# A four-layer gated attention and feed-forward stack: work moved off VectorE in one sublayer, kept context in another, filler products in two

## The edit

L1 attention reads the kept transposed context from `m.ct`, and no longer loads, transposes and copies it. Its values and transposed probabilities stand in buffers of 128 rows whose rows past 77 hold zeros, while the product still names whole buffers, now with 128 rows. The value bias is no longer added by a product: GpSimd adds the gated bias to x (softmax rows sum to one). Loops of L1 attention and GpSimd's loop in the L2 feed-forward part are written out. TensorE of L2 and L3 attention gets filler products (bf16, 512 columns, into a PSUM tile that is not yet in use), and L3's wait for the constants moves behind the first of them. In the L2 feed-forward part the normalisation moves from VectorE to GpSimd, the rounding of the hidden part from VectorE to ScalarE, and both clips go, since the scaled values are within 127 in size by their scale.

```diff
@@ -86,6 +86,19 @@
         part(i, turns - 1, False)
     for i in range(lag * (lanes - 1)):
         part(i, turns, False)
+
+
+def unrolled(eng, turns, lanes, places, steps):
+    lag = places // lanes
+    for i in range(places + min(steps), places * (turns + 1) + lag * (lanes - 1)):
+        turn, i = i // places - 1, i % places
+        for l in sorted(range(lanes), key=lambda l: (i - lag * l) % places):
+            place = (i - lag * l) % places
+            own_turn = turn if i >= lag * l else turn - 1
+            if place in steps and 0 <= own_turn < turns:
+                steps[place](own_turn, l)
+            if place - places in steps and 0 <= own_turn + 1 < turns:
+                steps[place - places](own_turn + 1, l)
 
 
 PHASES = range(8)
...
@@ -809,32 +821,26 @@
...
+            v=sb(f"v{l}", [128, D]), mx=sb(f"mx{l}", [S, 1]), neg=sb(f"neg{l}", [S, 1]), p=sb(f"p{l}", [S, SC]),
+            sum=sb(f"sum{l}", [S, 1]), r=sb(f"r{l}", [S, 1]), g=sb(f"g{l}", [S, 1]), pt=sb(f"pt{l}", [128, S]))
             for l in range(LANES)]
         ps = [mem.enter_context(nc.psum_tensor(f"a1_ps{l}", [128, 2, 512], F32)) for l in range(LANES)]
+        out_bias = sb("out_bias", [128, D])
         block = mem.enter_context(nc.Block())
-
-        @block.sync
-        def _(sp):
-            load_context(sp, io, s, lane, c_in, TURNS)
 
         @block.tensor
         def _(pe):
             def inputs(t, l):
                 pe.wait_ge(s.xn, nth(t, l))
-                pe.wait_ge(c_in[l], 16 * t + 16)
-                pe.transpose(ps[l][:, 0, 0:S], lane[l].xn[:], m.ident[:])
-                pe.transpose(ps[l][:, 0, S:S + SC], lane[l].c[:], m.ident[0:SC, 0:SC]).then_inc(s.xt_ps, 1)
+                pe.transpose(ps[l][:, 0, 0:S], lane[l].xn[:], m.ident[:]).then_inc(s.xt_ps, 1)
 
             def project(t, l):
                 pe.wait_ge(s.xt, nth(t, l))
                 pe.matmul(ps[l][:, 1, 0:S], m.wq1[:], lane[l].xt[:], start=True, stop=True)
-                pe.matmul(ps[l][:, 1, S:S + SC], m.wk1[:], lane[l].ct[:], start=True, stop=True)
-                pe.matmul(ps[l][0:SC, 1, 256:256 + D], lane[l].ct[:], m.wv1[:], start=True, stop=False)
-                pe.matmul(ps[l][0:SC, 1, 256:256 + D], m.ones_row[:, 0:SC], m.rows[:, m.row_bv1, :],
-                          start=False, stop=True).then_inc(s.qkv_ps, 1)
+                ct = m.ct[:, SC * (t * LANES + l):SC * (t * LANES + l) + SC]
+                pe.matmul(ps[l][:, 1, S:S + SC], m.wk1[:], ct, start=True, stop=True)
+                pe.matmul(ps[l][0:SC, 1, 256:256 + D], ct, m.wv1[:], start=True, stop=True).then_inc(s.qkv_ps, 1)
 
             def scores(t, l):
                 pe.wait_ge(s.qkv, nth(t, l))
@@ -848,7 +854,7 @@
                 pe.wait_ge(s.pt, nth(t, l))
                 pe.matmul(ps[l][:, 0, 0:D], lane[l].pt[:], lane[l].v[:], start=True, stop=True).then_inc(s.o_ps, 1)
 
-            staggered(pe, TURNS, LANES, PLACES, {0: inputs, 2: project, 5: scores, 8: transpose_p, 10: mix_v})
+            unrolled(pe, TURNS, LANES, PLACES, {0: inputs, 2: project, 5: scores, 8: transpose_p, 10: mix_v})
 
         @block.scalar
         def _(act):
@@ -857,14 +863,13 @@
 
             def inputs(t, l):
                 act.wait_ge(s.xt_ps, nth(t, l))
-                act.copy(lane[l].xt[:], ps[l][:, 0, 0:S])
-                act.copy(lane[l].ct[:], ps[l][:, 0, S:S + SC]).then_inc(s.xt, 1)
+                act.copy(lane[l].xt[:], ps[l][:, 0, 0:S]).then_inc(s.xt, 1)
 
             def copy_qkv(t, l):
                 act.wait_ge(s.qkv_ps, nth(t, l))
                 act.activation(lane[l].qt[:], ps[l][:, 1, 0:S], ACT.Identity, bias=m.bqk1[:, 0:1])
                 act.activation(lane[l].kt[:], ps[l][:, 1, S:S + SC], ACT.Identity, bias=m.bqk1[:, 1:2])
-                act.copy(lane[l].v[:], ps[l][0:SC, 1, 256:256 + D]).then_inc(s.qkv, 1)
+                act.copy(lane[l].v[0:SC, :], ps[l][0:SC, 1, 256:256 + D]).then_inc(s.qkv, 1)
 
             def exponential(t, l):
                 act.wait_ge(s.neg, nth(t, l))
@@ -873,9 +878,10 @@
 
             def copy_pt(t, l):
                 act.wait_ge(s.pt_ps, nth(t, l))
-                act.copy(lane[l].pt[:], ps[l][0:SC, 1, 0:S]).then_inc(s.pt, 1)
-
-            staggered(act, TURNS, LANES, PLACES, {0: inputs, 2: copy_qkv, 6: exponential, 8: copy_pt})
+                act.copy(lane[l].pt[0:SC, :], ps[l][0:SC, 1, 0:S]).then_inc(s.pt, 1)
+
+            act.wait_ge(s.zero, 2 * LANES)
+            unrolled(act, TURNS, LANES, PLACES, {0: inputs, 2: copy_qkv, 6: exponential, 8: copy_pt})
 
         @block.gpsimd
         def _(pool):
@@ -883,7 +889,18 @@
                 pool.wait_ge(s.var_eps, nth(t, l))
                 inverse_root(pool, lane[l].rstd[:], lane[l].var_eps[:], m, s.rstd)
 
-            staggered(pool, TURNS, LANES, PLACES, {-3: root_ln})
+            def add_bias(t, l):
+                xb = m.x[:, D * (t * LANES + l):D * (t * LANES + l) + D]
+                pool.wait_ge(s.xn, nth(t, l))
+                pool.tensor_tensor(xb, xb, out_bias[:], ALU.add).then_inc(s.xb, 1)
+
+            for l in range(LANES):
+                pool.memset(lane[l].v[:], 0.0).then_inc(s.zero, 1)
+                pool.memset(lane[l].pt[:], 0.0).then_inc(s.zero, 1)
+            pool.wait_ge(s.zero, 2 * LANES)
+            pool.tensor_scalar(out_bias[:], m.rows[:, m.row_bv1, :], m.tg[:, 1:2], None, ALU.mult).then_inc(s.out_b, 1)
+            pool.wait_ge(s.out_b, 1)
+            unrolled(pool, TURNS, LANES, PLACES, {-3: root_ln, 1: add_bias})
 
         @block.vector
@@ -910,10 +927,11 @@
             def residual(t, l):
                 xb = m.x[:, bass.ds((t * LANES + l) * D, D)]
                 dve.wait_ge(s.g, nth(t, l))
+                dve.wait_ge(s.xb, nth(t, l))
                 dve.wait_ge(s.o_ps, nth(t, l))
                 dve.scalar_tensor_tensor(xb, ps[l][:, 0, 0:D], lane[l].g[:], xb, ALU.mult, ALU.add).then_inc(s.x, 1)
 
-            staggered(dve, TURNS, LANES, PLACES, {
+            unrolled(dve, TURNS, LANES, PLACES, {
                 -3: stats, -2: normalise, 5: maximum, 8: gate, 10: residual})
 
 
@@ -1263,7 +1281,13 @@
                                    start=True, stop=True)
                 mm.then_inc(s.front_w, 1)
 
+            def keep_warm(times):
+                for _ in range(times):
+                    pe.matmul(t_ps[:, 0, :], m.identb[:], m.maskneg[:, 0:512], start=True, stop=True)
+
             def project(job, n):
+                if n == 0:
+                    keep_warm({"xt": 14, "kca": 8}.get(job, 3))
                 if job == "xt":
                     transpose_x(n)
                 elif job in ("kxa", "kxb"):
@@ -1693,11 +1717,16 @@
 
         @block.tensor
         def _(pe):
+            def keep_warm(times):
+                for _ in range(times):
+                    pe.matmul(t_ps[:, 0, :], m.identb[:], m.maskneg[:, 0:512], start=True, stop=True)
+
+            keep_warm(4)
             pe.wait_ge(s.bv, 1)
             pe.matmul(tail[:, 0:D], bv_all[:], m.wo3[:], start=True, stop=False)
             pe.matmul(tail[:, 0:D], m.ones_row[:], m.rows[:, m.row_bo3, :], start=False, stop=True
                       ).then_inc(s.tail_w, 1)
-            pe.wait_ge(s.const, 44)
+            keep_warm(8)
 
             def front_free(what):
                 if front_at[what]:
@@ -1711,6 +1740,9 @@
                 mm.then_inc(s.front_w, 1)
 
             def project_k(n, st):
+                if n == 0 and st == 0:
+                    keep_warm(12)
+                    pe.wait_ge(s.const, 44)
                 front_free((("ka", "kb")[st], n))
                 cols = slice(GROUP * SC * n, GROUP * SC * (n + 1))
                 pe.matmul(front[:, 0:GROUP * SC], wk[:, st, :], m.ct[:, cols], start=True, stop=False)
@@ -1718,10 +1750,14 @@
                           ).then_inc(s.front_w, 1)
 
             def project_q(n, st):
+                if n == 0:
+                    keep_warm(3)
                 front_free((("qa", "qb")[st], n))
                 pe.matmul(front[:], wq[:, st, :], xt[n % 2][:], start=True, stop=True).then_inc(s.front_w, 1)
 
             def project_v(n):
+                if n == 0:
+                    keep_warm(3)
                 front_free(("v", n))
                 for l in range(GROUP):
                     b = GROUP * n + l
...
+        less_round, plus_round = sb("less_round", [128, 1]), sb("plus_round", [128, 1])
         lane = [Names(
             stats=sb(f"stats{l}", [S, 6]), mv=sb(f"mv{l}", [S, 2]), var_eps=sb(f"var{l}", [S, 1]),
             rstd=sb(f"rstd{l}", [S, 1]), xn=sb(f"xn{l}", [S, D]), mx=sb(f"mx{l}", [S, 2]), clip=sb(f"clip{l}", [S, 2]),
@@ -2144,12 +2180,17 @@
         @block.scalar
         def _(act):
             def integers_x(t, l):
-                act.wait_ge(s.xb, nth(t, l))
-                act.activation(lane[l].xq[:], lane[l].xn[:], ACT.Identity, bias=less_round[:]).then_inc(s.xq, 1)
+                act.wait_ge(s.xa, nth(t, l))
```

(65 more changed lines are left out.)

## The computation

```python
def _L1_xattn_ref(q, k, v, Wq, bq, Wk, bk, Wv, bv):
    qp = jnp.einsum('bsd,de->bse', q, Wq) + bq
    kp = jnp.einsum('bsd,de->bse', k, Wk) + bk
    vp = jnp.einsum('bsd,de->bse', v, Wv) + bv
    scale = 1.0 / jnp.sqrt(jnp.asarray(kp.shape[-1], jnp.float32))
    logits = jnp.einsum('bqe,bke->bqk', qp, kp) * scale
    attn = jax.nn.softmax(logits, axis=-1)
    return jnp.einsum('bqk,bke->bqe', attn, vp)

def _L2_ffn_ref(x, w_gate, w_up, w_down):        # 128 -> 512 -> 128
    def _weight_quant(w):
        scale = 1.0 / jnp.clip(jnp.mean(jnp.abs(w)), 1e-05)
        wq = jnp.clip(jnp.round(w * scale), -1.0, 1.0) / scale
        return w + jax.lax.stop_gradient(wq - w)
    def _act_quant(x):
        scale = 127.0 / jnp.clip(jnp.max(jnp.abs(x), axis=-1, keepdims=True), 1e-05)
        xq = jnp.clip(jnp.round(x * scale), -128.0, 127.0) / scale
        return x + jax.lax.stop_gradient(xq - x)
    def _bitlinear(x, w):
        return jnp.einsum('bsi,oi->bso', _act_quant(x), _weight_quant(w))
    gate = jax.nn.silu(_bitlinear(x, w_gate))
    up = _bitlinear(x, w_up)
    return _bitlinear(gate * up, w_down)

# in every layer, L = 0 to 3, with _layernorm over the last axis:
x = x + jnp.tanh(g_xattn[L]) * xattn(_layernorm(x), ctx_1024, ...)
x = x + jnp.tanh(g_ffn[L]) * ffn(_layernorm(x), ...)
```

## Where the time went without the edit

| | us |
|---|---|
| time, median of 3 runs (2908.95 to 2909.54) | 2908.97 |
| the profiled execution's own time | 2918.4 |
| its span in the profile | 2916.7 |

### Its profile

One profiled execution on the slowest core, in us unless ns is written; L12 is line 12 of the kernel. 1 busy time (PEld: TensorE's weight loads), 2 busy tenths in 40 slices (PEclk: granted clock), 3 DMA queues, 4 the chain that ended last, 5 costly groups with the idle time before them and its releaser, 6 DMA issues. The chain is left out here.

```text
span 2916.7 us, 49063 instructions
## 1 busy us (share of the span) xinstructions
PE 2441.4 (84%) x18594; PEld 1694.0 (58%) x18594; DVE 1632.1 (56%) x4551; ACT 1255.0 (43%) x2498; POOL 568.2 (19%) x682
## 2 busy tenths in 40 slices
PE   5999999499899998998899996999999454888461
PEld 2777777477778777777566663455555122556341
DVE  4999999545455444547656653444543794454401
ACT  3676676345554555436323321333333452444130
POOL 2444444000000000002000003322221114210324
PEclk9999999799999999999999996899999555999576
DMA  2000000200000000001000000000000002000122
GB/s 80 4 3 2 3 3 1 96 1 0 0 0 0 0 0 0 0 11 51 1 1 1 0 1 11 1 2 1 2 2 2 1 0 65 2 2 2 42 63 69
DMA packets 36031, 38.23 MB, mean 13 GB/s; under 512 B 5488, under 2 KB 29872, under 8 KB 35248
## 3 DMA queue, kind: packets, MB, share of 16 engines
q1 hardware_dynamic: 28160, 23.34, 2.5%
q10 hardware_dynamic: 5680, 8.75, 1.0%
q0 software_dynamic: 2048, 4.20, 0.5%
HBM read 27.88 MB, written 8.39 MB: 12 GB/s over the span
## 5 line engine op out<-in xcount | busy, mean ns | idle before, releaser
L133 POOL TENSOR_TENSOR f_rstd<-f_var,minus_half 128x1 f32<-128x1 f32 (+1 forms) x136 | 79.2, 600 | 1045.8 <-DVE f_var L115 820.3
L1574 DVE TENSOR_REDUCE a_low<-a_s 128x4 f32<-128x820 f32 x128 | 129.5, 1011 | 243.9 <-PE a_s L1294 243.9
L755 DVE SCALAR_TENSOR_TENSOR f_hh<-f_ps,f_bu,f_hg 128x256 f32<-128x256 f32 x256 | 111.3, 479 | 166.6 <-ACT f_hg L639 166.6
L639 ACT ACTIVATE f_hg<-f_ps,f_bg 128x256 f32<-128x256 f32 x256 | 106.9, 471 | 206.8 <-PE f_ps L581 206.7
L1049 ACT ACTIVATE f_silu<-f_up 128x512 f32<-128x512 f32 x128 | 76.4, 597 | 237.4 <-PE f_up L997 237.2
L1125 DVE TENSOR_TENSOR f_hid<-f_silu,f_up 128x512 f32<-128x512 f32 x128 | 87.8, 687 | 117.0 <-ACT f_silu L1049 110.0
L590 PE MATMUL f_ps<-f_hh,f_wd 128*128 128x256 f32 x512 | 133.0, 382 | 16.4 <-DVE f_hh L755 16.4
L996 PE MATMUL f_up<-f_xt,f1w_w 128*128 128x512 f32 x256 | 135.8, 613 | 8.7 <-DVE f_hid L1125 8.6
L1006 PEld LDWEIGHTS f_y<-f1w_w,f_hid 128*128 128x128 f32 x1024 | 123.1, 192 | 26.8 <-issue 26.8
L581 PE MATMUL f_ps<-f_sl_all,f_wg 128*128 128x256 f32 x512 | 133.1, 382 | 5.8 <-ACT f_t_all L635 5.8
L997 PE MATMUL f_up<-f_xt,f1w_w 128*128 128x512 f32 x256 | 133.4, 603 | 0.0
(11 more groups left out here) (448 smaller groups left out, 6016.3 us busy)
## 6 DMA issues: line engine op xcount, KB each, us to landing
f1w_w<-in_L_ffn_W ACTq DMA_DIRECT2D x3, 1024.0 KB, 8.5
a_c<-in_ctx SPq DMA_DIRECT2D x64, 38.5 KB
f_wg<-in_L_ffn_Wg SPq DMA_DIRECT2D x1, 2048.0 KB, 9.6
f_wu<-in_L_ffn_Wu SPq DMA_DIRECT2D x1, 2048.0 KB, 14.0
f3w_w<-in_L_ffn_w ACTq DMA_DIRECT2D x1, 2048.0 KB, 8.0
f_rows_in<-f_zeros SPq DMA_DIRECT2D x4, 512.0 KB, 4.0
f_rows<-f_rows_in SPq DMA_DIRECT2D x8, 256.0 KB, 4.9
f_rows_out<-f_rows SPq DMA_DIRECT2D x8, 256.0 KB, 2.3
```

Source lines behind the costliest of these rows:

```text
L133: pool.tensor_tensor(out, in_, m.minus_half[0:in_.shape[0], 0:n], ALU.pow).then_inc(done, 1)
L639: ge = act.activation(hg[e % 2][:, c, :], gate_ps[e % 2][:, c, :], ACT.Gelu, bias=bg[:, e, c:c + 1])
L755: mul = dve.scalar_tensor_tensor(hh[k][:, c, :], up_ps[k][:, c, :], bu[:, e, c:c + 1], hg[k][:, c, :], ALU.add, ALU.mult)
L1574: dve.tensor_reduce(low_g, s_ps[:, :, 0:2 * SK].rearrange("p g (j n) -> p g j n", j=PAIR), AX.X, ALU.max, negate=True).then_inc(s.mx, 1)
```

## Forecast, written ahead of the run

It took VectorE to bound the L2 feed-forward, TensorE L1 attention, and TensorE at the low clock L2 attention's first part. Savings of 28 + 9 + 14 + 4 = 55 us gave 2854 us, range 2825 to 2885.

## On the chip

The kernel now needs 1.7% less time.

The changed kernel takes 2860.39 us (median; 2855.18 to 2866.64) where the kernel before, in the same rounds, takes 2909.26 us. The ratio is 0.983 with a 95% interval of 0.9801 to 0.9858: 1.7% faster, 49 us. The profiled execution spans 2853.5 us, the one of before 2916.7 us. These two executions lie 63 us apart, 14 us more than the medians, so stretches are compared one by one.

The account below looks back on a forecast made before the run.

Parts of the forecast that it names:

- four terms: Savings of 28 us in the L2 feed-forward, 9 in L1 attention, 14 in L2 attention and 4 in L3 attention.
- The L2 feed-forward part: forecast 28 us: L2 feed-forward, bound by VectorE: about 4.6 us a batch falls to 3.7, saving 28 us over 32 batches.
- the waiting on top of ScalarE's share: L2 feed-forward: VectorE 3.5 and ScalarE 3.2 us nearly tie; the longer chain costs some waiting, giving 3.7 us a batch.
- L1 attention: forecast 9 us: L1 attention: bias product and context transpose go, VectorE stands next; 0.3 us a batch, 9 us saved.
- bound by TensorE: L1 attention: TensorE, 8.69 of 10 us busy against VectorE's 7.72, sets about 2.4 us a batch.
- L2 attention: forecast 14 us from an earlier full clock: L2 attention: added products lift the clock 20 to 30 us earlier, saving about 14 us; otherwise they cost up to 5.
- L3 attention: forecast 4 us: L3 attention: starts behind a transfer that stays, so only 4 us saved.
- The zero rows: L1 attention: the zero rows alone were held for nothing.
- The strongest way to a slower kernel: Clock never earlier, warm-up products add 10 us, L2 feed-forward's longer chain over 4.6 us a batch: about 2920 us; slower: 0.02.

## Afterwards

### Why the prediction was right, and where its steps were wrong

The forecast was 2854 us, in a range of 2825 to 2885, for a kernel that had taken 2909; measured were 2860. Direction and size were right, the size in part by luck: the sum of 55 us was made of four terms, of which two were too large by 8 to 10 and by 7 us, and a gain of 10 us that was not foreseen, in a sublayer whose code is the same, made up for part of it.

The measured gain of 49 us has three causes of like size. With the L2 feed-forward part put back the changed kernel lost 20.1 us, with the filler products taken out 19.5 us, and with L1 attention put back 15.3 us. These add up to 55, not 49. In the profile with the old L1 attention the full clock came 20 us later in that sublayer than in the kernel before, and the same code took 6 us longer there (92.9 against 87.0). The new L1 attention alone, put into the kernel before, gave 10.1 us, and with that the three add up to 50.

**The L2 feed-forward part: forecast 28 us, measured 18.1 in its stretch, 20.1 in the total.** It was right that VectorE bound it, busy 111 of 120 us, and that ScalarE would come next. The failed step is the waiting on top of ScalarE's share. The forecast had VectorE at 3.5 us a batch and ScalarE at 3.2, nearly tied, and some waiting, 3.7 us in all. The period became 3.99 us. The new activation took 822 ns, where its sibling's 724 had been taken, but ScalarE's busy time was close to the estimate, at 76% or 3.05 us. The waiting was mis-sized: 0.95 us a batch where 0.5 had been counted. Inside ScalarE's fixed order lie two round trips to TensorE, whose granted clock is half (1.2 GHz) throughout this part: before the copy of the transposed tokens (0.38 us) and before the gate's activation (0.57 us). 3.05 and 0.95 us are the whole period. Before the change ScalarE had the same waits, and they cost nothing, since it then stood 48 us waiting for VectorE. VectorE, busy 3.16 us a batch, stood waiting for ScalarE's gate. That it is ScalarE's order that binds was shown by moving the rounding alone back to VectorE: the period fell to 3.69 us, with VectorE busy 96% of the time, the stretch from 145.3 to 134.2 us and the kernel to 2848.7 us. With that the forecast's 3.7 us and its 28 us were there (163.4 less 134.2 is 29), with the rounding left on VectorE, which the forecast had moved.

**L1 attention: forecast 9 us, measured 2.** The failed step is its first sentence, "bound by TensorE", read from a busy share of 87% against VectorE's 77%. TensorE lost the bias product and the context's transpose, and the period went from 2.44 to 2.34 us. What set it in the changed kernel was VectorE's fixed order with the wait for GpSimd's inverse root in it (12.8 us of waiting in this sublayer, 8.8 before). With the statistics taken two places earlier (a batch has three), a whole batch period ahead of the normalisation, and TensorE's program as it was, the period fell to 2.10 us and the stretch from 84.9 to 78.6 us. For the kernel before this is read from the trace alone: VectorE waited for the root there in 31 of 32 batches, and of each four batches of its hardware loop three took 2.31 to 2.42 us and the fourth 2.73, with a jump back in it at which VectorE waits for nothing but its next instruction. These stops came to 2.8 us at six jumps, against 0.3 with the loop written out, which is about what the sublayer gained. No run writes out the loop alone. Moving the bias to GpSimd added a cost on this same path: VectorE's normalisation took 468 ns instead of 346 while GpSimd added the bias to x, and 338 ns once the two no longer met, with the statistics taken earlier. That run so took away the wait and this cost together, and doesn't part them.

The Trainium skill, "SBUF — State Buffer", section "Who interferes with whom", says that VectorE in its faster two-port form and GpSimd lock one pair of SBUF ports against each other for a whole instruction. By that the slower normalisation is what is to be expected. The trace agrees in kind and not in size: in every batch but the first GpSimd's addition, by its recorded span, still had 0.38 us to run when the normalisation began, and the normalisation grew by 0.12 us only.

**L2 attention: forecast 14 us from an earlier full clock.** Without the fillers the stretch took 14.0 us more (500.3 against 486.3). The mechanism was right, with one difference: the forecast had the fillers lift the clock 20 to 30 us earlier, while in fact they never let it fall in the first 29 us (granted 0.99 against 0.55 of full over the first 30). It fell at 1775 us, 4.5 us after the last filler, and stayed at half for 17 us. The traces before and after the change lie 19.1 us apart; the rest goes with the moment at which the clock rises without fillers, 75 us into the sublayer before the change and 53 to 60 us in the run without fillers. Both kernels without fillers but with the new L1 attention took 500.3 us here, the one with the old 505.4. Whether L1 attention's code or chance shifts that moment is open, with a single trace of the old one.

**L3 attention: forecast 4 us, 5.6 us by the run without fillers.** The transfer of the biases still held its start, as was said: VectorE's first key copy waited 17.9 us for it, and 19.1 us before the change.

**Not foreseen: 10 us in the L1 feed-forward part, whose code is not changed.** Its hardware loop on VectorE had stopped for over 3 us at two of its jumps, with instructions being loaded meanwhile, and TensorE's clock fell after each stop (granted 0.83 in the 10 us after). The new L1 attention, which stands ahead of it in VectorE's program and is written out, ended this: 370.2 us became 360.1. It came back to 370.1 with the old L1 attention in the changed kernel, and fell to 360.4 with only the new one in the kernel before. That the loop's place against the blocks in which instructions are loaded is what counts fits this, but no run moved the loop by itself, or took the edits of L1 attention one by one, so it stays an inference.

The Trainium skill, "Advanced Engine Details and Errata", section ISA Cache, says that an engine other than TensorE keeps only two lines of 256 instructions each. By that rule a loop that lies across three lines reloads in every turn, and one that lies across two does not. The trace agrees in kind: nine instruction loads in two turns with the old code ahead, none with the new. In size it does not: each of the nine brought some 8 KB, where the page's line is 16 KB. Whether the loop lay across three lines is not shown, as no run here counts them.

The zero rows were held for nothing, and so they were: the product over 128 rows took 326 ns a pass, over 77 rows before 332. The strongest way to a slower kernel, in which GpSimd's normalisation binds the feed-forward part, did not come: GpSimd's normalisation took 797 ns of a 3.99 us period, and VectorE waited 2.8 us in all for it.

### What to carry to other kernels

Where engines run fixed orders and hand work to one another, an engine's period can be its busy time plus the round trips that lie inside its order, as ScalarE's 3.99 us were 3.05 and 0.95; before work is moved onto an engine, add to its busy time those of its waits that it has now hidden behind another. A busy share of 87% against 77% didn't name the bound here; the question is which engine's own wait lies on the cycle, and shifting one instruction in the order tells it at little cost.

Look at the groups whose idle time is released by "issue" at a loop's jump, together with the instruction queue's packets in that window: here such stops came and went with a change in another sublayer, so read unchanged sublayers too before a gain is booked. Filler products paid here where TensorE would have idled before a long product-bound stretch: 14 us in L2 attention and 5.6 in L3.

### What the runs showed of the hardware that was not expected

- While VectorE's loop of the L1 feed-forward part ran its later turns, instructions were loaded in nine blocks, 0.07 MB in all, and the loop stopped for 3.1 to 3.2 us at each of two jumps; with other code ahead of it none was loaded. The two stops and the half clock after them cost 10 us of 370.
- After 29 us at full clock with short products in the gaps, TensorE's clock fell at 1775 us, 4.5 us after the last of them and 1 us after a gap of 1.1 us between products. From 1775 to 1790 us it was busy 13.24 of 15 us, at half clock.
- Without fillers the same order of products found the full clock 53 to 60 us into L2 attention in one kernel and 75 us in another, which took 5 us longer, and in the old L1 attention 14 us in one and 34 us in another, which took 6 us longer. The Trainium skill, "TensorE: Matmul & The Clock Gate", Part 1, says that the number of products run at the low clock before the rise differs between runs of the same kernel. No run here shows that, since each kernel has one trace.
- An activation with a scale for each row and a bias took 822 ns on 128x512 in fp32, with a constant scale and bf16 out 724 ns.
